# Weight loads moved from the sync engine's queue to ScalarE's, four low parts from GpSimd to VectorE, and new orders on every queue

**Trace summary.** How to read it: one execution, slowest core, us unless ns; L and a number is a source line. 1 busy time by engine, 2 the same in 40 slices (tenths; PEclk the granted TensorE clock), 3 DMA queues, 4 the chain that set the end, 5 groups by cost and what they waited for, 6 DMA issues and landing times.

```text
span 1024.4 us, 16580 instructions
## 1 busy us (share of the span) xinstructions
PE 922.7 (90%) x4272; PEld 751.0 (73%) x4272; DVE 793.2 (77%) x1287; ACT 589.6 (58%) x1161; POOL 724.6 (71%) x580
## 2 busy tenths in 40 slices
PE   2875999999999999989998999989998999899864
PEld 1664887877887877877886877877887788777643
DVE  6879777786869686877878686887778696889863
ACT  2477554466545653565555654556446564568984
POOL 5315778587776868587777867587758778588885
PEclk9986999999999999999999999999999999999996
DMA  7014664266525564356515563456525652566301
GB/s 238 13 36 115 161 164 114 58 154 164 140 60 138 150 148 107 74 146 167 142 45 147 155 154 78 99 150 167 127 55 146 156 146 67 128 201 174 90 32 61
DMA packets 153577, 124.61 MB, mean 122 GB/s; under 512 B 33616, under 2 KB 132176, under 8 KB 153552
## 3 DMA queue, kind: packets, MB, share of 16 engines
q1 hardware_dynamic: 153552, 124.33, 47.1%
HBM read 45.48 MB, written 3.28 MB: 48 GB/s over the span
## 4 chain that ended last, share of the span: by engine, by line
POOL 48%; issue 31%; PE 8%; DVE 7%; ACT 2%; SPq 1%; POOLq 1%; DMA 1%; DVEq 0%; ACTq 0%
POOL pT L961 25%; POOL rope_a L956 8%; POOL wqkv_lo L945 5%; POOL oT_lo L966 5%; PE ps_s L611 3%; POOL wo_lo L949 2%; SPq L494 1%; PE ps_r L663 1%; POOL rstd L938 1%; PE ps_s L634 1%; DVE x_sb L1044 1%; PE ps_s L635 1%; PE ps_s L636 1%; DVE prob L1118 1%; PE ps_s L693 1%
## 5 line engine op out<-in xcount | busy, mean ns | idle before, releaser
L961 POOL TENSOR_TENSOR pT<-pT,pT_hi 128x512 fp32r<-128x512 f32 x288 | 373.7, 1318 | 140.7 <-ACT pT_hi L798 140.5
L788 ACT ACTIVATE prob<-ps_s,neg_max 128x128 f32<-128x128 f32 (+7 forms) x256 | 188.3, 738 | 132.3 <-DVE neg_max L1113 94.0
L798 ACT CAST pT_hi<-pT 128x512 fp32r<-128x512 f32 x288 | 172.3, 619 | 122.4 <-PE ps_o L650 77.2
L1118 DVE STREAM_TRANSPOSE prob<-prob 128x768 f32<-128x768 f32 (+4 forms) x192 | 185.3, 968 | 69.8 <-ACT prob L788 69.2
L1113 DVE CUSTOM_DVE_ANT_0 ps_s<-ps_s,mask_b 128x128 f32<-128x128 f32 (+7 forms) x256 | 188.9, 768 | 20.1 <-PE ps_s L636 19.3
L634 PE MATMUL ps_s<-kT_hi,qT_hi 128*128 128x512 f32 (+3 forms) x384 | 136.8, 356 | 18.2 <-ACT prob L788 7.9
L648 PE MATMUL ps_o<-pT_hi,v_hi 128*128 128x512 f32 x288 | 118.7, 412 | 31.3 <-DVE o_sb L1134 23.5
L956 POOL TENSOR_TENSOR rope_a<-rope_a,rope_b 128x1024 f32<-128x1024 f32 (+1 forms) x48 | 106.1, 2210 | 41.4 <-DVE rope_b L1091 41.4
L635 PE MATMUL ps_s<-kT_lo,qT_hi 128*128 128x512 f32 (+3 forms) x384 | 133.2, 347 | 0.0
L636 PE MATMUL ps_s<-kT_hi,qT_lo 128*128 128x512 f32 (+3 forms) x384 | 133.0, 346 | 0.0
L611 PE MATMUL ps_s<-xT_hi,wqkv_hi 128*128 128x512 f32 x384 | 121.8, 398 | 3.1 <-ACT prob L788 3.1
(11 more groups left out here) (103 smaller groups left out, 1619.3 us busy)
## 6 DMA issues: line engine op xcount, KB each, us to landing
pT<-prob SPq DMA_DIRECT2D x192, 128.0 KB, 2.6
pT<-prob SPq DMA_DIRECT2D x192, 96.0 KB, 2.4
inv_b<-inverses SPq DMA_DIRECT2D x64, 256.0 KB, 3.5
pT<-prob SPq DMA_DIRECT2D x128, 112.0 KB, 2.6
pT<-prob SPq DMA_DIRECT2D x128, 80.0 KB, 2.2
stage<-in_L_attn_wq_dram SPq DMA_DIRECT2D x32, 256.0 KB, 2.6
stage<-in_L_attn_wo_dram SPq DMA_DIRECT2D x64, 128.0 KB, 2.9
pT<-prob SPq DMA_DIRECT2D x64, 64.0 KB, 2.1
```

Of the source, the lines that this page charges most:

```text
L788: nc.scalar.activation(to[:, i], src, ACT.Exp, bias=neg_max[:, c:c + 1], scale=-1.0, accum_out=row_sum[:, c:c + 1]).then_inc(exp_done, 1)
L798: nc.scalar.copy(by_quad(pT_hi[:, b % HI_BUFS, :]), pT_block(b).bitcast(F32)).then_inc(pT_hi_done, 1)
L961: nc.gpsimd.tensor_tensor(block, block.bitcast(F32), by_quad(pT_hi[:, b % HI_BUFS, :]).bitcast(F32), ALU.subtract).then_inc(pT_lo_done, 1)
L1118: nc.vector.transpose(prob_unit(u), prob_unit(u)).then_inc(prob_turned, 1)
```

**Old kernel.**

| | before |
|---|---|
| time, median of 3 (lowest to highest) | 1021.77 us (1020.4 to 1025.68) |
| the profiled execution's own time | 1026.15 us |
| its span | 1024.4 us |
| TensorE busy with matmuls | 922.7 us (90%) |
| VectorE busy | 793.2 us (77%) |
| GpSimd busy | 724.6 us (71%) |
| ScalarE busy | 589.6 us (58%) |
| mean granted TensorE clock | 0.973 |

**Reference program.**

```python
x = L0_attn_x                                            # (1, 1024, 512)
h = _layernorm(x)
xq, xk, xv = h @ wq, h @ wk, h @ wv                      # 32, 8 and 8 heads of 128
xq, xk = _apply_rope(xq, cos, sin), _apply_rope(xk, cos, sin)
scores = einsum('bhqd,bhkd->bhqk', xq_t, k_t) / sqrt(128) + mask
attn = softmax(scores, axis=-1)
out = einsum('bhqk,bhkd->bhqd', attn, v_t)
x = x + _layernorm(out @ wo)
w_q = fp4_e2_quant_per_group(weight)
x_q = fp4_e2_quant_per_token(_layernorm(x))
x = x + _layernorm(einsum('bsi,oi->bso', x_q, w_q) + bias)
```

**Modification.** The loads of the weights, `load_qkv` and `load_wo`, are issued by ScalarE (kinds k and l in its list) and no longer by the sync engine. In the part "first" the four low parts of wq, wk and wv (kind h) are made by VectorE and no longer by GpSimd; in the loop GpSimd makes them as before. In the sync engine's first list, x and the identity matrix e are loaded in a new sequence. All fifteen lists have a new order, and the point in the sequence at which the loop turns over is another one: part "first" ends with fewer tiles of the first group begun. The lists of "first" and those of ScalarE and GpSimd in the loop are shown, with the code.

```diff
 ORDERS = {
     ("TensorE", "first"): """
-        N0' N1' N2' N3' N4' N5' P0' P1' N6' P2' N7' U0' P3' S0' S1' S2' S3' S4' P4' S5' S6' S7' P5' O0' O1'
-        O2' U1' S8' S9' S10'""",
+        N0' N1' N2' N3' P0' N4' N5' P1' N6' P2' N7' U0' P3' S0' S1' S2' S3' S4' S5' P4' S6' S7' O0' P5'""",
 ...
     ("ScalarE", "first"): """
-        K0' K1' N0' N1' N2' K2' N3' K3' N4' N5' L0' y0' C0' N6' N7' L1' U0' V0' C1' C2' y1' S0' S1' S2' S3'
-        y2' S4' S5' E0' C3' y3' E1' L2' E2' E3' S6' U1' C4' L3' O0' C5' S7' V1' E4' E5'""",
+        k0' k1' K0' K1' k2' N0' k3' K2' N1' N2' N3' K3' l0' y0' N4' N5' C0' y1' N6' N7' U0' l1' C1' L0' V0'
+        C2' L1' y2' S0' S1' S2' l2' C3' S3' y3' E0' S4' S5' L2' E1' E2' l3' S6'""",
 ...
     ("VectorE", "first"): """
-        A0' A1' B0' B1' A2' A3' I0' B2' N0' N1' N2' A4' B3' A5' A6' N3' B4' B5' Z0' B6' A7' N4' N5' P0' B7'
-        Y0' P1' N6' C0' N7' P2' C1' C2' V0' P3' S0' S1' S2' D0' Y1' S3' D1' S4' R0' D2' D3' R1' P4' S5' Y2'
-        D4' D5' C3' S6' S7' P5' Y3' R2' O0' D6' C4' C5' D7' V1' S8' R3'""",
+        A0' I0' B0' A1' h0' h1' B1' A2' A3' N0' B2' B3' h2' N1' A4' N2' h3' N3' B4' Z0' A5' A6' A7' B5' P0'
+        Y0' B6' N4' N5' P1' B7' C0' N6' P2' N7' Y1' V0' C1' C2' P3' S0' S1' D0' S2' S3' Y2' R0' R1' D1' D2'
+        D3' S4' C3' S5' Y3' P4' D4' D5' S6' O0' S7' R2'""",
 ...
     ("GpSimd", "first"): """
-        A0' A1' K0' A2' K1' A3' A4' K2' A5' K3' A6' A7' P0' P1' L0' P2' P3' P4' E0' L1' E1' L2' P5' E2' L3'
-        O0' E3' M0'""",
+        A0' A1' A2' A3' A4' A5' P0' A6' A7' P1' P2' L0' L1' P3' E0' E1' E2' P4' M0'""",
 ...
     ("DMA", "first"): """
-        x0' x1' K0' x2' K1' m0' e0' x3' K2' K3' w0' c0' L0' L1' n0' D0' D1' I0' D2' L2' J0' D3' I1' D4' D5'
-        L3' q0' I2' D6' J1' D7'""",
+        x0' e0' m0' x1' x2' x3' w0' c0' n0' D0' D1' D2' I0' D3' q0' I1' J0' D4' D5'""",
 ...
     ("ScalarE", "body"): """
-        S8 S9 O1 E6 E7 K0' K1' S10 E8 E9 O2 S11 S12 S13 E10 E11 S14 O3 E12 E13 E14 K2' S15 K3' S16 S17 E15
-        S18 E16 E17 E18 S19 E19 E20 O4 S20 S21 E21 E22 E23 S22 S23 E24 E25 C0' E26 O5 E27 C1' E28 C2' U0'
-        E29 E30 E31 E32 E33 E34 V0' O6 S0' E35 S1' S2' S3' C3' E0' O7 S4' L0' L1' S5' S6' S7' E1' E2' U1'
-        L2' L3' C4' C5' E3' O0' V1' E4' E5'""",
+        O0 S7 L3 E3 k0' C4 E4 U1 C5 O1 V1 E5 E6 k1' S8 S9 K0' E7 K1' S10 k2' O2 S11 E8 E9 k3' K2' S12 K3'
+        S13 S14 S15 E10 E11 S16 E12 E13 E14 O3 S17 E15 E16 E17 S18 E18 O4 E19 S19 E20 l0' S20 S21 E21 E22
+        S22 S23 E23 E24 E25 C0' E26 O5 C1' E27 E28 C2' l1' U0' E29 E30 E31 E32 V0' E33 S0' C3' E34 O6 S1'
+        E35 S2' S3' E0' S4' S5' O7 E1' E2' L0' L1' l2' S6' l3' L2'""",
 ...
     ("GpSimd", "body"): """
-        E4 E5 O1 E6 E7 E8 E9 K0' O2 K1' E10 E11 O3 E12 E13 E14 K2' K3' E15 E16 E17 E18 E19 E20 O4 E21 E22
-        E23 P0' E24 E25 E26 E27 P1' E28 P2' O5 E29 E30 E31 E32 E33 O6 E34 E35 P3' O7 L0' L1' P4' E0' E1' E2'
-        P5' L2' L3' O0' E3'""",
+        L2 O0 L3 E3 P5 E4 E5 O1 E6 K0' E7 K1' O2 E8 E9 K2' K3' E10 E11 E12 E13 E14 O3 E15 E16 E17 P0' E18
+        E19 E20 O4 E21 E22 E23 E24 P1' O5 E25 E26 E27 P2' E28 E29 E30 E31 E32 P3' E33 E34 E35 O6 O7 E0' E1'
+        E2' L0' L1' P4'""",
 ...
-            def load_qkv(G, kt):
-                sp.wait_ge(stage_free, upto(CHUNKS, G, kt - 1))
-                rows = slice(kt * P, (kt + 1) * P)
-                b = kt % 2
-                sp.dma_start(stage[:, b, 0:QW], wq[rows, bass.ds(G * QW, QW)]).then_inc(staged[b], 16)
-                sp.dma_start(stage[:, b, QW:QKW], wk[rows, bass.ds(G * P, P)]).then_inc(staged[b], 16)
-                sp.dma_start(stage[:, b, QKW:QKVW], wv[rows, bass.ds(G * P, P)]).then_inc(staged[b], 16)
-
-            def load_wo(G, h):
-                sp.wait_ge(stage_free, upto(CHUNKS, G, KT + h - 1))
-
-                rows = wo[bass.ds(G * QW + h * P, P), :].rearrange("(d r) c -> r d c", r=2)
-                for r in range(2):
-                    sp.dma_start(stage[r * (P // 2):(r + 1) * (P // 2), h % 2, 0:DIM], rows[r]).then_inc(staged[h % 2], 16)
-
 ...
                 for kind, n, nxt in STAGES["DMA", part]:
-                    if kind == "K":
-                        load_qkv(g + nxt, n)
-                    elif kind == "L":
-                        load_wo(g + nxt, n)
-                    elif kind == "D":
+                    if kind == "D":
                         place_turned(g + nxt, n)
                     elif kind == "I":
                         save_inverse(g + nxt, n)
 ...
+            def load_qkv(G, kt):
+                act.wait_ge(stage_free, upto(CHUNKS, G, kt - 1))
+                rows = slice(kt * P, (kt + 1) * P)
+                b = kt % 2
+                act.dma_start(stage[:, b, 0:QW], wq[rows, bass.ds(G * QW, QW)]).then_inc(staged[b], 16)
+                act.dma_start(stage[:, b, QW:QKW], wk[rows, bass.ds(G * P, P)]).then_inc(staged[b], 16)
+                act.dma_start(stage[:, b, QKW:QKVW], wv[rows, bass.ds(G * P, P)]).then_inc(staged[b], 16)
+
+            def load_wo(G, h):
+                act.wait_ge(stage_free, upto(CHUNKS, G, KT + h - 1))
+
+                rows = wo[bass.ds(G * QW + h * P, P), :].rearrange("(d r) c -> r d c", r=2)
+                for r in range(2):
+                    act.dma_start(stage[r * (P // 2):(r + 1) * (P // 2), h % 2, 0:DIM], rows[r]).then_inc(staged[h % 2], 16)
 
 ...
                 for kind, n, nxt in STAGES["ScalarE", part]:
                     if kind == "N":
                         copy_x(banks, n)
+                    elif kind == "k":
+                        load_qkv(g + nxt, n)
+                    elif kind == "l":
+                        load_wo(g + nxt, n)
                     elif kind == "K":
                         high_qkv(g + nxt, n)
                     elif kind == "L":
             def normalise_x(t):
                 normalised(x_sb[:, t, :], x_sb[:, t, :], t).then_inc(xn_ready, 1)
 
+            def first_low_qkv(G, kt):
+                dve.wait_ge(split_hi, CHUNKS * G + kt + 1)
+
+                halves = [w[:, kt, :].rearrange("p (h r d) -> p h r d", r=2, d=P // 2) for w in (wqkv_hi, wqkv_lo)]
+                src = stage[:, kt % 2, :].rearrange("p (h d r) -> p h r d", r=2, d=P // 2)
+                nc.vector.tensor_tensor(halves[1], src, halves[0].bitcast(F32), ALU.subtract).then_inc(stage_free, 1)
+
             def low_x(banks, t):
                 dve.wait_ge(xT_hi_done, t + 1)
                 rows = slice(t * P, (t + 1) * P)
                         low_x(banks, n)
                     elif kind == "I":
                         bf16_constants()
+                    elif kind == "h":
+                        first_low_qkv(g + nxt, n)
                     elif kind == "Z":
                         weight_scale()
                     elif kind == "P":
```

More of the change, by code:

```diff
@@ L79 @@
     ("TensorE", "first"): """
-        N0' N1' N2' N3' N4' N5' P0' P1' N6' P2' N7' U0' P3' S0' S1' S2' S3' S4' P4' S5' S6' S7' P5' O0' O1'
-        O2' U1' S8' S9' S10'""",
+        N0' N1' N2' N3' P0' N4' N5' P1' N6' P2' N7' U0' P3' S0' S1' S2' S3' S4' S5' P4' S6' S7' O0' P5'""",
     ("TensorE", "body"): """
-        W0 O3 O4 O5 S11 W1 O6 O7 S12 O8 O9 S13 S14 S15 S16 W2 S17 O10 O11 W3 O12 O13 O14 S18 S19 P0' O15 S20
-        O16 O17 S21 S22 O18 O19 O20 S23 P1' O21 O22 W4 O23 O24 O25 P2' O26 O27 P3' O28 O29 W5 O30 O31 U0'
@@ L85 @@
-        S0' O32 O33 S1' S2' S3' W6 O34 O35 S4' P4' W7 S5' S6' S7' P5' U1' O0' O1' O2' S8' S9' S10'""",
+        O1 O2 W0 U1 O3 O4 S8 S9 S10 O5 S11 S12 W1 O6 S13 O7 S14 W2 O8 O9 S15 S16 P0' S17 O10 O11 S18 O12 O13
+        S19 O14 W3 O15 O16 S20 O17 S21 O18 S22 O19 O20 S23 P1' O21 O22 O23 W4 O24 P2' O25 O26 O27 P3' O28
+        U0' O29 O30 S0' O31 W5 S1' S2' S3' O32 O33 O34 S4' S5' O35 W6 P4' W7 S6' S7' O0' P5'""",
     ("TensorE", "last"): """
-        W0 O3 O4 O5 S11 S12 S13 W1 O6 O7 O8 O9 S14 S15 S16 W2 O10 O11 S17 O12 S18 S19 O13 O14 W3 S20 O15 O16
@@ L88 @@
-        O17 G0 S21 S22 S23 O18 O19 O20 W4 O21 X0 X1 O22 O23 X2 O24 X3 G1 O25 O26 O27 W5 G2 O28 H0 O29 W6 O30
-        H1 O31 O32 G3 O33 O34 O35 H2 G4 W7 H3 G5 H4 G6 H5 H6 G7 H7""",
+        O1 O2 U1 W0 O3 S8 S9 O4 O5 S10 S11 S12 W1 S13 O6 S14 O7 O8 O9 S15 S16 W2 S17 S18 O10 O11 O12 O13 O14
+        S19 S20 W3 S21 O15 O16 S22 O17 S23 O18 O19 O20 X0 W4 O21 O22 G0 X1 X2 O23 O24 O25 X3 W5 O26 G1 O27
+        O28 O29 H0 G2 H1 W6 O30 O31 O32 G3 O33 H2 O34 O35 G4 W7 H3 G5 H4 G6 H5 H6 G7 H7""",
     ("ScalarE", "first"): """
-        K0' K1' N0' N1' N2' K2' N3' K3' N4' N5' L0' y0' C0' N6' N7' L1' U0' V0' C1' C2' y1' S0' S1' S2' S3'
@@ L98 @@
     ("ScalarE", "last"): """
[L99 to L102, removed]
+        C4 O0 L3 S7 U1 E3 E4 E5 C5 V1 S8 S9 O1 S10 E6 E7 S11 b0 E8 E9 O2 S12 S13 E10 S14 E11 E12 d0 S15 b1
@@ L103 @@
+        O3 S16 E13 E14 S17 r0 S18 E15 E16 E17 d1 S19 E18 E19 S20 E20 O4 S21 b2 E21 E22 E23 X0 S22 O5 E24 S23
+        E25 G0 r1 X1 X2 X3 E26 b3 b4 d2 E27 E28 E29 r2 E30 d3 O6 E31 E32 G1 b5 r3 G2 E33 d4 E34 E35 r4 d5 O7
```

(49 more changed lines are left out.)

**Forecast.** TensorE was taken to bound the loop. Prologue -2 us and -3 to -4 us, loop about -3.5 us and ending 0 summed to about -9 us: 1013 us, range 999 to 1027 us.

**Outcome.** Change in run time: +0.77%.

| | before | after |
|---|---|---|
| time, median of 5 (lowest to highest) | 1022.65 us (1020.4 to 1025.68) | 1031.08 us (1025.21 to 1033.63) |
| ratio to before, 95% interval | | 1.0077 (1.0056 to 1.0098) |
| traced execution: its time, its span | 1026.15, 1024.4 us | 1025.21, 1023.2 us |
| mean granted TensorE clock of the traced execution | 0.973 | 0.966 |

The kernel became slower by 0.8%: a small change, but the interval of the ratio does not reach 1.

A forecast was written before the change was run, and what follows sets the result against it.

The forecast's parts named there:

- The step that failed: Loop: moving the weight loads' issues adds about 8.4 us a turn to ScalarE, 62.6 to about 71 of 113 us, no bound.
- The rival that was named: Loop: ScalarE waits for GpSimd's low parts and at issues; 2 us lost a turn, 1033 us; slower by over 0.5%: 0.20.
- The prologue: Ahead of the loop: -2 us for the earlier start and -3 to -4 us of idle time from 90 to 100 us.
- the first part: Prologue: identity matrix loaded second, so an earlier start, net of VectorE's extra work: -2 us.
- the estimated 1.4: Prologue: us for each low part of 768 columns on VectorE, by proportion from 1.93 us for 1024; 5.8 us for four.
- The second part: Prologue, 90 to 100 us: first product with V ahead of the last projection, its scaling no longer holding products; -3 to -4 us.
- The loop: Seven turns of the loop: about -0.5 us a turn, -3.5 us in all.
- wins almost nothing: Weight loads moved from the sync queue to ScalarE's: TensorE did not wait for them, so this alone gains almost nothing.
- The ending: Behind the loop: no change, 0 us.

**Why the prediction was wrong.**

The prediction was 1013 us, and faster with a chance of 0.56; the kernel takes 1031.08 us in place of 1022.65.

**The main cause is a stall at the branch back of ScalarE's loop, together with packets of code.** With the weight loads, a turn of ScalarE's loop grew from 244 to 307 recorded instructions. Every turn then had five packets of 8 KB on queue 14, in place of none, and ScalarE stood 2.8 to 4.1 us at the branch back, which had taken 0.24 to 0.27 us. The branch had come to lie just ahead of work for the first product with wo, so TensorE stood 3.4 to 5.3 us a turn there (22.7 and 24.1 us over six turns in two traces), and its granted clock was 0.50 for 3.4 or 6.8 us behind each of these waits. With 72 empty instructions ahead of the loop, which move it in the code and change nothing in it, the same kernel took 1005.47 us: 25.6 us less than without them, and 1.6% less than the kernel before. With 20 of them, too few to help, it took 1028.26 us. With the loop's loads back on the sync queue a turn had 245 recorded instructions and the stall was gone as well, though that kernel was slow for another reason (ScalarE's casts of wq, wk and wv stood 88.3 us for their loads, in place of 24.1). Stall and packets came together (both traces of the changed kernel, and 20 empty instructions) and were absent together (both traces of the kernel before, 72 empty instructions, and the loads on the sync queue); that ScalarE stands for these packets is argued from that, and why they come anew in every turn is not shown.

**The step that failed** is the one that priced the move of the loads by their issues alone: "it costs ScalarE, which goes from 62.6 to about 71 us of 113 and still is no bound". The busy share was rightly no bound, and an issue did cost ScalarE about what it had cost the sync engine (0.35 and 0.49 us). But the move also lengthened the program of a loop, and that price, some 3 to 4 us of ScalarE's time a turn at the branch, was in no term of the sum. It was in no row of the kernel before either: queue 14, on which these packets came, brought none between 188 and 902 us.

**The rival that was named** (ScalarE stands at its waits and at the issues, 2 us lost a turn, 1033 us) came near in time by another way. ScalarE did become the engine that is late, but by the stall at its branch; the kernel with 72 empty instructions still issues the loads from ScalarE, and it is the fastest of all.

**The prologue** was forecast 5 to 6 us shorter: 2 us for the earlier start, net of VectorE's extra work, and 3 to 4 us of the idle time between 90 and 100 us. Up to a point of equal work in the first group (the 21st block of probabilities times V) it was 6.4 us shorter, 145.2 against 151.6 us, and 3.8 us in a second pair of traces. That the total came near is luck, since the first part had the wrong sign. The earlier identity matrix let TensorE begin at 7.91 in place of 10.57 us, but the first block of scores, with the same 132 matmuls behind it, began at 63.06 in place of 57.57 us (60.46 and 56.70 in the second pair). Between the two TensorE waited 15.6 us for the layer norm and the low parts of x, both made by VectorE, in place of 8.7. VectorE's four low parts of the weights took 0.95 us each, not the estimated 1.4, but VectorE also stood 5.4 us ahead of them for ScalarE's casts. How much of the delay is theirs and how much comes from the new order is not shown. The second part had the right cause: the scaling of the first product with V no longer held up the products behind it, a wait of 8.7 us was gone, and from 90 to 100 us TensorE was busy 6.95 us in place of 2.50.

**The loop** was forecast to win 0.5 us a turn. Without the stall it won more: with the 72 empty instructions six turns took 662.0 in place of 678.9 us, 2.8 us less a turn. With the stall they took 684.5 us, 0.9 us more a turn, and 1.5 more in the second pair of traces. The changed kernel no longer has 21.9 us of TensorE's waits in six turns, those for the scaled output, the low part of k and the transposition of V. Of the 16.9 us won without the stall, 9.9 are shorter waits and 7.0 are shorter busy time for the same matmuls (652.05 to 645.03 us). The prediction had counted the idle time alone as what could be won. How the gain divides between the orders and the moved loads is not shown, so that the move of the loads "wins almost nothing" is not settled either: with the loop's loads put back on the sync queue, behind the turned probabilities, the kernel took 1084.15 us, but at places that were badly chosen.

**The ending** was forecast unchanged, and was (193.9 and 193.5 us).

**What to carry to other kernels.**

A move between engines also moves instructions: count how many recorded instructions a turn of the receiving engine's loop has before and after, its register operations included, and look in the profile's page at the packets of the instruction queues. A number that grows with the turns (here 45 in place of 15, 30 of them five in each of six turns) went here with a stall of 3.0 to 4.1 us at each branch back. The stall showed as idle time that ends in "issue" on the first work behind the branch (18.6 us in six turns), and empty instructions ahead of the loop (72, with 20 as a control) told the place of the loop in the code from the order of its work. A bad total can hide a gain: cut both traces at marks of equal work before the orders are judged, and cut a prologue more than once, since a loss in its first part can hide behind a gain in its second.

**What the runs showed of the hardware.**

ScalarE's loop was slow or fast by where it began in the code: with 307 recorded instructions a turn, unchanged, its branch back took 2.8 to 4.1 us with no empty instructions ahead of the loop (two traces), 2.7 to 3.5 us with 20 of them and 0.26 to 0.29 us with 72. In the slow loop of the changed kernel the last packet of a turn started with 3 to 7 of its 307 recorded instructions left. The five packets a turn had 8 KB and came one at a time, the last two 132 (20 empty instructions) and 136 recorded instructions apart; packets of 16 KB came only on another queue, ten in every run. How much of its code ScalarE holds at a time was not shown.

The second cost was the clock: ahead of the first product with wo TensorE waited some 3 us a turn longer with the stall than without it (22.7 against 5.5 us in six turns), and its granted clock was 0.53 and 0.55 in the 3.4 us behind two of these waits. The same matmuls of six turns took 655.01 us with the stall, at a mean clock of 0.98, and 645.03 us without it, at 1.00.
